# Where the causal mask stands in VectorE's order: beside the next pair's scores, or beside its own value products

## The diff under test

The mask of a diagonal pair is issued by VectorE at the plan's entry V of the same pair, for every diagonal pair. The plan, the other engines and all semaphores stay as they are, so what VectorE has to do between S of the next pair and V (evictions, squares for the normalisation) now comes ahead of the mask.

```diff
@@ -777,9 +777,7 @@
         v.wait_ge(set_done, 6)
         v.wait_ge(c_in, 32)
         for i, (what, a, b) in enumerate(PLAN):
-            if what == "S" and b == 0 and a and PAIRS[a - 1][3] >= 0:
-                mask(v, a - 1)
-            elif what == "V" and a == NP - 1 and PAIRS[a][3] >= 0:
+            if what == "V" and PAIRS[a][3] >= 0:
                 mask(v, a)
             elif what == "e":
                 evict(v, a)
```

## What the kernel has to compute

```python
scores = einsum('bhqd,bhkd->bhqk', Qh, Kh) / sqrt(dk)
scores = where(causal, scores, -1e30)
out = einsum('bhqk,bhkd->bhqd', softmax(scores), Vh)   # then @ W_O
x = layernorm(x + attention(x))
h = silu(x @ w_gate) * (x @ w_up)
x = layernorm(x + sparsify_2to4(h) @ w_down)
```

## The kernel as it stood

| | |
|---|---|
| median of 2 runs | 4574.93 us (4437.54 and 4712.31) |
| the profiled execution | 4439.42 us, span 4437.9 us |
| TensorE busy | 4145.2 us (93%) |
| ScalarE busy | 1232.7 us (28%) |
| VectorE busy | 973.1 us (22%) |
| granted TensorE clock | 0.976 of full speed |

### One profiled run, no edit

How to read it: one execution, slowest core, us unless ns; L and a number is a source line. 1 busy time by engine, 2 the same in 40 slices (tenths; PEclk the granted TensorE clock), 3 DMA queues, 4 the chain that set the end, 5 groups by cost and what they waited for, 6 DMA issues and landing times.

```text
span 4437.9 us, 52565 instructions; the slowest of 8 cores (4408.3 to 4437.9 us)
## 1 busy us (share of the span) xinstructions
PE 4145.2 (93%) x19875; PEld 1816.5 (41%) x20272; DVE 973.1 (22%) x1622; ACT 1232.7 (28%) x1399; POOL 293.4 (7%) x559
## 2 busy tenths in 40 slices
PE   5879989998998878999999999999999999999997
PEld 2333433433333223444444444444444444444443
DVE  2233242223211122322222220000222222220001
ACT  0224456556776771111111110001311111110001
POOL 0000000000000000000000000000000000000000
PEclk8989999999999999999999999999999999999998
DMA  7655654564434542444444444445644444444444
GB/s 141 126 128 129 121 133 124 116 139 118 114 107 125 123 107 43 91 76 76 76 77 76 77 72 76 76 80 119 143 76 77 77 77 77 77 72 74 76 76 119
DMA packets 202982, 431.25 MB, mean 97 GB/s; under 512 B 67056, under 2 KB 110960, under 8 KB 201328
## 3 DMA queue, kind: packets, MB, share of 16 engines
q0 software_dynamic: 79920, 271.42, 35.8%
q1 hardware_dynamic: 122816, 156.44, 11.6%
HBM read 636.26 MB, written 62.91 MB: 158 GB/s over the span
## 4 chain that ended last, share of the span: by engine, by line
PE 85%; DMA 6%; issue 3%; ACT 3%; DVE 2%; POOL 0%; ACTq 0%; DVEq 0%; SPq 0%; POOLq 0%
PE ps L739 40%; PE ps L755 20%; PE ps L708 6%; PE ps L687 4%; PE ps L612 4%; PE ps L637 3%; PE ps L650 2%; PE ps L660 2%; ACT ar L974 2%; DMA ar<-wo 2%; DMA kspill<-ar 1%; DMA vspill<-ar 1%; DMA ar<-bw 1%; PE ps L626 1%; PE ps L603 1%
## 5 line engine op out<-in xcount | busy, mean ns | idle before, releaser
L739 PE MATMUL ps<-ar 128*128 128x512 bf16 x8029 | 1762.7, 380 | 12.4 <-DVE ar L841 2.1
L739 PEld LDWEIGHTS ps<-ar 128*128 128x128 bf16 x8192 | 801.4, 98 | 973.4 <-issue 8.2
L974 ACT ACTIVATE ar<-ps 128x1024 bf16<-128x1024 f32 (+1 forms) x864 | 797.5, 975 | 591.0 <-PE ps L687 589.2
L755 PE MATMUL ps<-ar 128*128 128x512 bf16 x4010 | 881.7, 379 | 7.9 <-DVE ar L879 3.4
L755 PEld LDWEIGHTS ps<-ar 128*128 128x128 bf16 x4096 | 399.6, 98 | 483.7 <-issue 4.3
L708 PE MATMUL ps<-ar 128*128 128x512 bf16 (+3 forms) x1877 | 437.9, 355 | 31.9 <-DVE ar L809 24.5
L879 DVE TENSOR_TENSOR ar<-ar,ps 128x1024 bf16<-128x1024 bf16 x128 | 156.3, 1221 | 1261.2 <-PE ps L739 1261.2
L1016 ACT ACTIVATE ar<-ar 128x1024 bf16<-128x1024 bf16 x128 | 135.3, 1057 | 1062.2 <-DVE ar L929 1019.4
L687 PE MATMUL ps<-ar 64*128 64x512 bf16 (+3 forms) x1920 | 291.9, 359 | 60.8 <-ACT ar L974 33.6
L612 PE MATMUL ps<-ar 128*128 128x512 bf16 x1017 | 275.5, 385 | 22.8 <-DMA ar<-wk 17.3
L708 PEld LDWEIGHTS ps<-ar 128*128 128x128 bf16 x1920 | 177.7, 99 | 232.2 <-issue 80.6
(11 more groups left out here) (81 smaller groups left out, 1493.3 us busy)
## 6 DMA issues: line engine op xcount, KB each, us to landing
ar<-wg POOLq DMA_DIRECT2D x128, 512.0 KB, 5.1
ar<-wu POOLq DMA_DIRECT2D x128, 512.0 KB, 5.0
ar<-wd POOLq DMA_DIRECT2D x128, 512.0 KB, 5.0
ar<-vspill SPq DMA_DIRECT2D x24, 768.0 KB, 6.1
ar<-xs POOLq DMA_DIRECT2D x32, 512.0 KB, 15.2
ar<-vspill SPq DMA_DIRECT2D x24, 576.0 KB, 5.7
ar<-wq POOLq DMA_DIRECT2D x24, 512.0 KB, 6.8
kspill<-ar SPq DMA_DIRECT2D x96, 128.0 KB, 2.3
```

Of the source, the lines that this page charges most:

```text
L739: mm = t.matmul(bank(bb + 2 * gu + th), ring[i % 4][:, kc * 128:(kc + 1) * 128], A(x1off(blk) + kc * 1024 + th * 512, 512), start=(kc == 0 ...
L755: mm = t.matmul(bank(tt), A(hoff(blk, 4 * q16 + r) + tt * 128, 128), ring[i % 4][:, r * 512:(r + 1) * 512], start=(q16 == 0 and r == 0), s ...
L974: a.activation(es[x % 2][:, c0:c0 + w * n].rearrange("p (b n) -> p b n", b=w), ps[:, 512 * b0:512 * (b0 + w)].rearrange("p (b n) -> p b n" ...
```

## A guess before measuring

The prediction took TensorE to bound this stretch. Late evictions +60 us, normalisations +8 us and 30 us coming back gave about +38 us on 4437.5 us; it predicted 4473 us, range 4442 to 4510 us.

## On the chip

Change in run time: +1.6%.

The change makes the kernel slower by 1.6%: the ratio to the kernel before is 1.0159, with a 95% interval of 1.0142 to 1.0176. In some executions of every kernel, among them the profiled one after the change and the one with longer evictions behind the masks, one die (four of the eight cores) runs at a lower clock and takes longer; ratios, times and means of cores are taken without it unless the text says otherwise. The fastest of the other executions took 4437.1 us before and 4507.4 us after, 70.3 us apart. The prediction was 4473 us, with a range up to 4510 us; the executions after the change took 4507.4 to 4516.6 us, on both sides of that end.

What follows compares the result with a forecast made beforehand.

Steps and rivals of the forecast that it cites:

- Bound by TensorE, with the mask hardly in its way before: Fused stage: TensorE bounds it; diagonal value products wait for their mask in only 27 places, 24.5 us together.
- The price of one late eviction, 0.9 us on average: Before value products: fill, eviction, mask cost about 1.4 us, less 0.22 us per fill still to come; about 0.9 us each.
- The price of the move, 60 us for 60 to 70 evictions and 8 us for the normalisations: Masks behind 60 to 70 evictions add about 60 us; the variance chain at three normalisations adds 8 us.
- 30 us come back: Deduction for the fused stage: perhaps 20 us from ScalarE and weight loads catching up, perhaps 10 us from banks freed earlier.
- Some 20 us: Scores wait 33.6 us for ScalarE; a stalled TensorE lets ScalarE and weight loads catch up, perhaps 20 us.
- The 10 us for banks that come free earlier: Evictions no longer behind a mask that waits for an exponential free banks earlier, worth perhaps 10 us.
- the forecast of +38 us: Whole kernel: 60 + 8 - 30, about +38 us on 4437.5 us, 0.9% slower.

Runs made afterwards that it cites:

- the one with longer evictions behind the masks: Against the kernel before: 37 masks moved behind late evictions, and VectorE copies 256 or 384 bank columns once more ahead of each of those evictions; 4512.1 us.

## Review

### Why the prediction was wrong

The main cause of the measured outcome is that 71 of the 192 masks came to stand behind evictions or squares that end late in the interval (the stretch from the scores of the next pair to the value products), and VectorE does its work in order, so that the value products wait for fill, eviction and mask in a row. The value products' wait for VectorE rose from 24.3 to 88.9 us (means of four cores), 64.6 us of the 70.3 us by which the kernel became slower. Moving only the 37 masks that stand behind a late, ordinary eviction made the kernel slower by 0.95% (0.58 to 1.32), about 42 us; moving only the 11 behind squares, the variance chain (VectorE's operations that form the variance of the normalisation) or an eviction that waited for a store cost 0.65% (0.39 to 0.90), about 29 us. With 19.9 us of extra copies put ahead of 37 evictions, the attention part grew by 19 to 25 us where the masks stood behind them and by about 2 us where they stood ahead.

- **Bound by TensorE, with the mask hardly in its way before.** Right: the value products waited 24.5 us for masks before.
- **The price of one late eviction, 0.9 us on average.** The prediction took 1.4 us for eviction and mask, less 0.22 us for each fill that still stands behind the eviction. The rule is right: on core 5 the commonest wait for the 37 masks with at most two fills behind is 1.34 us with no fill (6 of 9), 1.13 us with one (3 of 11) and 0.91 us with two (9 of 17). Its terms were not: as written, 0.5 + 0.69 + 0.4 us make 1.6 us. In the trace after the change the eviction starts 0.18 us after the end of the last fill (743.95 to 744.13 us), and the mask starts 0.60 us after the eviction, before that has ended.
- **The price of the move, 60 us for 60 to 70 evictions and 8 us for the normalisations.** Close in sum, but by luck: 68 us were forecast, 64.6 us measured. Pair by pair (cores 5 to 7), the 60 ordinary evictions made the value products wait 43.5 us longer and not 60, about 0.7 us each, because in 23 of them three or more fills still follow and hide much of the chain. The six masks at the normalisations added 8.4 us, as forecast. The sum had no term for five masks behind an eviction that waits for the store of its staging tile; they added 17.7 us. The longest such wait on core 4 was 6.31 us. The masks that did not move waited 4.7 us less.
- **30 us come back.** This is the step that failed. Some 20 us were to come from ScalarE and the weight loads catching up while TensorE stands, but the scores' wait for ScalarE fell only from 34.3 to 30.9 us. The new stalls and the old waits lie at different pairs: on core 5, of 56 new stalls only 4 are followed by scores that had waited for ScalarE before, for 3.0 us together, and of the 76 pairs whose scores waited only 3 are diagonal, while masks are only at diagonal pairs. The 10 us for banks that come free earlier measured 7.1 us, on core 4 nearly all of it in one place, where a wait of fills of 7.30 us became a wait of value products of 6.31 us. With nothing moved but 23 masks whose eviction stands three or more fills ahead, no gain showed: the cores took 10.1 us longer. DMA waits gave 4.5 us. That makes 15.0 us, half of what was put down.
- **What the sum left out.** More time went to TensorE's lower clock: 63.2 instead of 49.5 us in the attention part, 13.7 us that cancel the rest of the give-back. So 64.6 - 15.0 + 13.7 = 63.3 us, against 65.0 us by which the attention part grew. Of the other 5 us, 2.7 lie ahead of the first value product (142.8 us from the start before, 145.5 us after); the rest was not taken apart. Most of the clock's share comes with the long holds. Over the whole kernel, as means over the cores of all executions, the time lost to the clock was 93.7 us before and 107.7 us after; it was 95.9 us with only the 37 masks moved, 95.8 us with only the 23, and 105.9 us with only the 11. So about 37 us of short new waits came with 2 us lost to the clock, and 26 us of long ones with 12 us. Why long ones cost more is open.

So the direction and the main mechanism were right, and the forecast of +38 us was about half of the +70 us, because its deduction of 30 us was 15 us too large and the clock took back nearly all that was left of it. (The 38 us on 4437.5 us make 4475.5 us, where the forecast says 4473; this changes nothing.)

### What to carry to other kernels

On an engine that works in order, a short instruction that another engine waits for belongs ahead of work that can itself wait (an eviction for its matmuls, a staging tile for its store), at the earliest place where its input is ready; to stand next to its consumer in the list bought nothing here. The cost of moving it back can be counted from the program's order: for each move, the time of the chain behind the last fill, less what the bottleneck engine still has to do. Ask of each instruction in front what it can itself wait for: here five masks behind an eviction that waited for a store kept TensorE waiting more than twice as long as the six at the normalisations. Do not deduct a give-back unless the rows show waits at the same places, and count the clock too when the bottleneck engine gets new pauses, the long ones above all.

### What was not expected of the hardware

Some pauses of TensorE in the attention part of about 2 us were followed by stretches at the lower of its two clocks, 1.2 instead of 2.4 GHz. In the kernel after, a wait of 2.02 us for a mask was followed by value products and fills at half speed; in the 5.60 us up to the end of that wait TensorE had been busy for 2.75 us only. The rows are a timeline and then three stretches. Of a stretch they give start and end, length, the busy time of PE, of its weight loads, of VectorE, ScalarE and GpSimd, the granted clock, the share of the DMA engines' time and GB/s:

```profile
733.69 1.81 PE L708 MATMUL ps<-ar 128*128 128x512 bf16 x4 [2.02 <-DVE ar L807]
...
735.29 1.49 PE L626 MATMUL ps<-ar 128*128 128x512 bf16 x3
...
739.42 0.81 PE L708 MATMUL ps<-ar 128*128 128x384 bf16 x4 [1.34 <-DVE ar L807]
```

```profile
728.00:733.60 5.60, 2.75 (x14) 0.69 (x12) 3.44 (x7) 2.73 (x4) 0.00 (x0) 1.00 0.57 164
733.60:736.70 3.10, 3.01 (x7) 0.89 (x7) 0.00 (x0) 0.00 (x0) 0.00 (x0) 0.53 0.12 42
736.70:740.00 3.30, 1.91 (x11) 0.76 (x12) 1.02 (x2) 1.02 (x1) 0.00 (x0) 0.93 0.01 4
```

Four value products of 512 columns took 1.81 us there, against 1.03 us for four in the kernel before at the same place (699.90 us). The clock was back at full speed when the next pair's value products ran, and the pause of 1.34 us ahead of those was not followed by a slow stretch. The longest slow stretch of the kernel after on core 4 lies at the first normalisation, where several waits follow each other. After the change:

```profile
648.00:656.00 8.00, 5.24 (x14) 1.26 (x14) 3.76 (x8) 0.27 (x1) 0.00 (x0) 0.50 0.00 0
656.00:664.00 8.00, 6.54 (x22) 2.15 (x24) 1.96 (x4) 2.50 (x4) 0.00 (x0) 0.50 0.09 25
```

and the same work before:

```profile
618.00:626.00 8.00, 6.46 (x20) 1.60 (x22) 4.92 (x12) 1.51 (x2) 0.00 (x0) 0.62 0.01 2
626.00:634.00 8.00, 5.24 (x34) 2.08 (x33) 4.45 (x9) 3.05 (x5) 0.00 (x0) 1.00 0.00 0
```

No run here separates what makes the clock fall; the rows say only what went ahead of it.
